# Picked one-hots of a seven-pass graph kernel written as fp8 by VectorE

### Which function is being tuned?

```python
def _sage_conv(x, src, dst, Wl, b, Wr, n_nodes):
    msgs = x[src]                                  # a row for every edge
    agg = jax.ops.segment_sum(msgs, dst, num_segments=n_nodes)
    deg = jax.ops.segment_sum(jnp.ones((src.shape[0],), x.dtype), dst, num_segments=n_nodes)
    agg = agg / jnp.maximum(deg, 1.0)[:, None]
    return agg @ Wl + b + x @ Wr

h = jax.nn.relu(_sage_conv(h, src, dst, W1l, b1, W1r, N))   # pass 0
h = jax.nn.relu(_sage_conv(h, src, dst, W2l, b2, W2r, N))   # pass 1
# passes 2 to 4: attention; passes 5 and 6: segment_max of x[src]
```

### What does the change do?

DVE writes the one-hots as fp8 (`saturate=False`, as the cast had it), in two buffers for each pass that TensorE reads and SP stores. The casts of ACT (`narrow`) and the small buffer go. The semaphore of the stores becomes one for each buffer; DVE waits on it, before it writes a buffer again, in place of waiting for the cast. SP's store of group g+3 is issued in iteration g and waits for DVE's one-hots of group g+3; before, the store of group g+2 stood there, waiting for its cast.

```diff
-        made_at = {(0, 0, 0): (bias_flat, 0), (0, 1, 0): (bias_flat, HOT),
-                   (0, 0, 1): (work, 2 * STEPS), (0, 1, 1): (work, LOW_AT + 17 * D),
-                   (1, 2, 0): (work, MORE_AT), (1, 2, 1): (work, MORE_AT + HOT)}
-        hot_made = {key: a[:, at:at + HOT].bitcast(BF16).rearrange("p (i e) -> p i e", e=P)
-                    for key, (a, at) in made_at.items()}
         KEPT_AT = NB * P // 4
+        made_at = {(0, 0): (bias_flat, 0), (0, 1): (work, 2 * STEPS),
+                   (1, 0): (work, MORE_AT), (1, 1): (work, MORE_AT + KEPT_AT)}
+        def made_flat(k, b):
+            (a, at), n = made_at[k, b], len(made(k))
+            return a[:, at:at + n * KEPT_AT].bitcast(F8).rearrange("p (u n) -> p u n", u=n)
+        hot_made = {(k, u, b): made_flat(k, b)[:, i, :].rearrange("p (i e) -> p i e", e=P)
+                    for k, b in made_at for i, u in enumerate(made(k))}
...
                 if g - 2 >= PICK_FROM:
-                    v.wait_ge(s_small, made_number(k, g - 2, len(made(k)) - 1) + 1)
+                    v.wait_ge(s_kept[g % 2], source_loads(k, g - 2))
...
-                                              tile_no[:, t0:t1, :], ALU.is_equal)
+                                              tile_no[:, t0:t1, :], ALU.is_equal, saturate=False)
...
-                        if made(k) and PICK_FROM <= g + 2 < GROUPS:
-                            narrow(k, g + 2)
...
-            def narrow(k, g):
-                for i, u in enumerate(made(k)):
-                    act.wait_ge(s_onehot, made_number(k, g, i) + 1)
-                    if i == 0 and made_group(k, g):
-                        act.wait_ge(s_kept, 16 * made_group(k, g))
-                    act.copy(hot_small[:, i, :], hot_made[k, u, g % 2].rearrange("p i e -> p (i e)"), saturate=False)\
-                        .then_inc(s_small, 1)
...
-                    if made(k) and PICK_FROM <= g + 2 < GROUPS:
-                        keep(k, g + 2)
+                    if made(k) and g + 3 < GROUPS:
+                        keep(k, g + 3)
                     if kept(k) and PICK_FROM + 2 <= g + 3 < GROUPS:
                         sp.wait_ge(s_pick, pick_number(k, g + 1, len(kept(k)) - 1) + 1)
                         load_kept(k, g + 3)
...
-                sp.wait_ge(s_small, made_number(k, g, n - 1) + 1)
-                sp.dma_start(kept_hots[first:first + n].rearrange("u p n -> p u n"), hot_small[:, 0:n, :])\
-                    .then_inc(s_kept, 16)
+                sp.wait_ge(s_onehot, made_number(k, g, n - 1) + 1)
+                sp.dma_start(kept_hots[first:first + n].rearrange("u p n -> p u n"), made_flat(k, g % 2))\
+                    .then_inc(s_kept[g % 2], 16)
```

More of the change, by code:

```diff
@@ L230, in gnn_kernel @@
         tile_no = h_flat[:, 0:NB * P // 2].bitcast(BF16).rearrange("p (i e) -> p i e", e=P)
-        hot_small = h_flat[:, NB * P // 2:NB * P].bitcast(F8).rearrange("p (u n) -> p u n", u=2)
         tile_base = sb("tile_base", [P, 1])
@@ L326, in gnn_kernel, with made @@
         columns_turned = work[0:PICKED // 2, columns_at:columns_at + 2 * P].rearrange("p (a e) -> p a e", a=2)
-        HOT = NB * P // 2
-        made_at = {(0, 0, 0): (bias_flat, 0), (0, 1, 0): (bias_flat, HOT),
-                   (0, 0, 1): (work, 2 * STEPS), (0, 1, 1): (work, LOW_AT + 17 * D),
-                   (1, 2, 0): (work, MORE_AT), (1, 2, 1): (work, MORE_AT + HOT)}
-        hot_made = {key: a[:, at:at + HOT].bitcast(BF16).rearrange("p (i e) -> p i e", e=P)
-                    for key, (a, at) in made_at.items()}
-        KEPT_AT = NB * P // 4
+        def made(k):
+            return MADE.get(k, [])
+        KEPT_AT = NB * P // 4
+        made_at = {(0, 0): (bias_flat, 0), (0, 1): (work, 2 * STEPS),
[5 more added lines that the diff above has]
+                    for k, b in made_at for i, u in enumerate(made(k))}
         def kept_flat(k, b):
@@ L418, in gnn_kernel @@
         s_onehot = sem("pick_onehots_made")
-        s_small = sem("pick_onehots_narrowed")
-        s_kept = sem("pick_onehots_stored")
+        s_kept = [sem(f"pick_onehots_stored_{b}") for b in range(2)]
         s_back8 = [sem(f"pick_onehots_loaded{b}") for b in range(2)]
@@ L439, in picks @@
             return PICKS[k] if k in PICKS and g >= PICK_FROM else 0
-        def made(k):
-            return MADE.get(k, [])
         def kept(k):
@@ L1031, in run_pass @@
                     if made(k):
-                        v.wait_ge(s_kept, 16 * (made_group(k, GROUPS - 1) + 1))
+                        for g in (GROUPS - 2, GROUPS - 1):
+                            v.wait_ge(s_kept[g % 2], source_loads(k, g))
                 else:
@@ L1824, in store_rows @@
                     load_sources(k, PICK_FROM + 2)
+                    keep(k, PICK_FROM)
                 if kept(k):
-                    sp.wait_ge(s_kept, 16 * made_group(1 if k == 1 else 2, PICK_FROM))
+                    for g in (GROUPS - 2, GROUPS - 1):
+                        sp.wait_ge(s_kept[g % 2], source_loads(0 if k == 1 else 1, g))
                     sp.wait_ge(s_vec, MARK[f"parts{k}"])
```

### What does the profiler show before the change?

The page is one execution under the profiler, slowest core; times in us unless marked ns, Lnnn a source line. Parts: engine busy times, 40 slices in busy tenths (PEclk is TensorE's granted clock), DMA queues, the critical chain, the costliest instruction groups (busy, mean ns, idle before and its releaser), DMA issues.

```text
span 6944.6 us, 50187 instructions
## 1 busy us (share of the span) xinstructions
PE 2905.2 (42%) x16167; PEld 1697.0 (24%) x16167; DVE 4652.1 (67%) x4805; ACT 3559.7 (51%) x3315; POOL 4901.6 (71%) x5138
## 2 busy tenths in 40 slices
PE   4666668898700000010000010000015999779996
PEld 2333334555400000000000000000013555445554
DVE  7666666777677888778888868888875444344443
ACT  6777756777444444424444424444444554444553
POOL 6766657777577777667777747777755777677776
PEclk8888879999855555555555555555557999889997
DMA  4544535666455555455555535555533666556664
GB/s 142 164 162 155 165 128 188 210 212 210 152 162 170 165 168 168 146 163 168 170 163 168 168 121 168 168 164 168 171 104 126 210 208 210 174 167 212 207 210 153
DMA packets 393806, 1182.41 MB, mean 170 GB/s; under 512 B 97482, under 2 KB 134650, under 8 KB 393651
## 3 DMA queue, kind: packets, MB, share of 16 engines
q1 hardware_dynamic: 187319, 670.76, 27.1%
q0 software_dynamic: 206336, 510.27, 25.4%
HBM read 711.86 MB, written 478.42 MB: 171 GB/s over the span
## 4 chain that ended last, share of the span: by engine, by line
POOL 60%; issue 24%; ACT 8%; DVE 5%; DMA 2%; PE 1%; DVEq 0%; POOLq 0%; SPq 0%; ACTq 0%
POOL arena L1949 60%; ACT outs L1446 3%; ACT H L1461 2%; ACT arena L1424 1%; ACT banks_ps L1429 1%; DVE arena L773 1%; PE banks_ps L1585 1%; DVE outs L757 0%; DVE work L926 0%; DVE bn_st L585 0%; PE banks_ps L1562 0%; ACT banks_ps L1430 0%; ACT H L1293 0%; DMA arena<-table,src_i 0%; DVE banks_ps L922 0%
## 5 line engine op out<-in xcount | busy, mean ns | idle before, releaser
L1949 POOL DMA_INDIRECT arena<-table,src_i x4894 | 4674.0, 955 | 1765.4 <-issue 1573.3
L1625 PE MATMUL pair_ps<-arena,work 128*128 128x384 bf16 x13500 | 2331.8, 337 | 461.8 <-DVE arena L773 342.3
L757 DVE TENSOR_TENSOR_SCAN outs<-arena,banks_ps 128x1920 f32<-128x1920 f32 x224 | 930.5, 4154 | 1321.5 <-ACT banks_ps L1430 1321.5
L1625 PEld LDWEIGHTS pair_ps<-arena,work 128*128 128x128 fp8e4 (+1 forms) x13500 | 1350.0, 101 | 1436.7 <-issue 625.6
L1597 PE MATMUL pair_ps<-ident,tails 128*128 128x128 f32 x9 | 2.7, 438 | 3107.9 <-DVE tails L1044 3107.9
L1446 ACT COPY outs<-outs 128x1792 f32<-128x1792 f32 (+1 forms) x228 | 732.6, 3215 | 493.6 <-DVE outs L757 493.6
L1597 PEld LDWEIGHTS pair_ps<-ident,tails 128*128 128x128 f32 x9 | 1.5, 211 | 3110.1 <-DVE tails L1044 3110.1
L926 DVE TENSOR_TENSOR_SCAN work<-work,banks_ps 128x1920 f32<-128x1920 f32 x168 | 697.7, 4153 | 5.8
L1308 ACT ACTIVATE LD<-DE 128x112 f32<-128x112 f32 x168 | 49.8, 296 | 1163.0 <-DVE DE L880 1163.0
L871 DVE TENSOR_TENSOR pair_ps<-pair_ps,arena 128x1792 f32<-128x1792 f32 x168 | 341.4, 2032 | 452.0 <-DMA arena<-table,src_i 452.0
L1429 ACT COPY banks_ps<-arena 128x1792 f32<-128x1792 f32 x224 | 370.5, 1654 | 363.1 <-DMA arena<-table,src_i 362.7
(11 more groups left out here) (245 smaller groups left out, 3030.0 us busy)
## 6 DMA issues: line engine op xcount, KB each, us to landing
rows_plain<-outs SPq DMA_DIRECT2D x220, 896.0 KB, 4.2
rows_att<-outs SPq DMA_DIRECT2D x165, 1008.0 KB, 4.2
work<-kept_hots SPq DMA_DIRECT2D x108, 1200.0 KB
arena<-table,src_i POOLq DMA_INDIRECT x4894
kept_hots<-H SPq DMA_DIRECT2D x54, 800.0 KB, 6.8
work<-kept_hots SPq DMA_DIRECT2D x54, 800.0 KB
kept_hots<-H SPq DMA_DIRECT2D x54, 400.0 KB, 6.9
qchunks<-qtable SPq DMA_DIRECT2D x3, 3136.0 KB, 15.0
```

Source lines behind the costliest of these rows:

```text
L757: v.tensor_tensor_scan(sums_plain, decay_plain, msg, 0.0, *ops).then_inc(s_agg, 1)
L1625: ins = pe.matmul(pick_bank[u], hot[:, t, :], parts3[:, :, t, :], start=t == 0, stop=t == NB - 1)
L1949: pool.indirect_dma_start(dst, None, tab, bass.IndirectOffsetOnAxis(ap=idx, axis=0))\
```

### What were the times without the change?

| | us |
|---|---|
| median of 3 runs (6945.73 to 6951.76) | 6951.71 |
| the profiled execution's own time | 6946.23 |
| its span | 6944.6 |
| busy in the span: PE 42%, DVE 67%, ACT 51%, POOL 71% | |
| all ACT casts to fp8: 108 + 54, each about 2.86 | 306.0 + about 154 |
| all gathers on POOL, 4894 of 0.955 | 4674.0 |
| store of the one-hots in pass 0, from issue to landing (median) | 6.8 |
| store of a group's sums, from issue to landing (median) | 4.2 |

### What happened to the run time?

New time over old: 1.003, so close to no change.

| | before | after |
|---|---|---|
| median of 12 runs each, us | 6949.49 | 6970.88 |
| ratio of after to before, 95% interval | | 1.003 (1.0021 to 1.0039) |
| span of the profiled execution, us | 6944.6 | 6968.7 |
| start of the first table store behind pass 0, us | 1001.6 | 996.2 |
| start of the first table store behind pass 1, us | 1870.0 | 1894.9 |

The kernel became 21 us slower. The periods are the mean distance between the starts of DVE's sums scan, groups 5 to 50 of each pass. The store times split the difference of the two spans: pass 0 with its surroundings gained 5.4 us, pass 1 lost 30.3 us (868.4 to 898.7), and all that follows took the same (5074.6 and 5073.8 us). The groups in the middle of pass 0 gained 0.26 us each; its first scan began 3.8 us later (72.8 for 69.1), since DVE makes its first one-hots ahead of it, and that took part of the gain.

A forecast was written before the change was run, and what follows sets the result against it. The prediction took the small-buffer loop to bound pass 0, then POOL after the change, with pass 1 already at POOL's pace. Pass 0's some 52 us, pass 1's cost and some us back gave 6951.7 less 50, 6902 us; range 6886 to 6932.

The forecast's parts named there:

- The loop in pass 0: Pass 0: casts wait for the previous group's store through the single small buffer, setting 16.1 us a group; the change removes this.
- the 52 us forecast: Pass 0's forecast gain: 16.1 less 15.1 us a group, times 54 groups, some 52 us.
- The 16.1 us: Pass 0's time a group before the change, read from 875 us for 654 gathers, 12 to a group.
- the 91.1 us of waiting: Pass 0: idle time of ACT's casts waiting for the store of the group before, read as 91.1 us in 48 groups.
- POOL as the next bound, at 15.1 us: Pass 0 after the change: twelve gathers at pass 1's pace of 1.258 us each take 15.1 us a group.
- DVE's price: One-hot instructions slow from 493 to 815 ns; 3.2 us more a group in pass 0, about 14.1 us, still below POOL.
- "Some us back" on POOL: Passes 0 and 1: gathers may lose the little lengthening that DVE's fast mode gives them, returning some us.
- Pass 1: Already at POOL's pace, so its removed cast gives nothing; DVE's added work and SP's later load cost 0 to 10 us.
- The counter-case: Pass 1's one-hots, store, load, picks loop closes at 14.8 us, costing 45; pass 0 at 15.9; 6985 us; slower 0.06.

### Why was the prediction wrong?

**Main cause.** While DVE makes one-hots it reads two sources in SBUF, and a gather that POOL starts in that time is held until the running DVE instruction ends. The change made that instruction longer, 0.82 us for 0.49, and the gathers under it went from 0.94 us for most (mean 1.01) to 1.17 us for most (mean 1.21). In the sum the same 4894 gathers kept POOL busy for 95 us more. With the one-hots' second source moved to PSUM, and nothing else, every gather under them took 0.94 to 0.96 us again and the changed kernel took 6878.3 us beside 6959.5 of the kernel before. With bf16 output and no other part of the change, but instructions as long, the kernel took 6993.9 us beside 6959.5, with the same lengthened gathers; there pass 1 took 903.8 us with the second source in SBUF and 863.6 us with the same f32 source in PSUM, at the same length of instruction. The sum closes: in pass 0 the change gained 78.5 us by the loop that it opened and lost all but 5.4 of them to held gathers, and in pass 1 it lost 30.3 us to them.

The Trainium skill, "SBUF — State Buffer", section "Who interferes with whom", says that a DVE instruction with two inputs in SBUF contends with a GpSimd instruction that reads SBUF, and that one with at most one SBUF input, outside modes that an instruction with two tensor sources lacks, does not. The runs agree: 1.17 us with two, 0.94 with one. The same section of the Trainium skill tells of a probe in which such an instruction did not stall a DMA that GpSimd issued, and infers a reason. Here it does stall the indirect gathers, and the measurement decides.

**The loop in pass 0.** The prediction said that the casts, waiting for the store of the group before, close a loop of 16.1 us a group that the change would open. That was right as a mechanism, and it was worth more than the 52 us forecast: with undisturbed gathers on both sides, the change brought a group from 16.6 to 15.0 us and pass 0 down by 78.5 us. One turn of it before the change:

```profile
501.21 5.62 ACT L1461 CAST H<-bias 128x3200 fp8e4<-128x3200 bf16 x2 [3.60 <-DMA kept_hots<-H]
...
506.74 3.28 ACT L1446 COPY outs<-outs 128x1792 f32<-128x1792 f32 x1
...
510.05 0.32 SPq L1836 DMA_DIRECT2D rows_plain<-outs  x1
...
510.88 0.87 SPq L1859 DMA_DIRECT2D kept_hots<-H  x1
...
517.87 5.62 ACT L1461 CAST H<-work 128x3200 fp8e4<-128x3200 bf16 x2 [3.86 <-DMA kept_hots<-H]
```

SP issues the store of the one-hots behind that of the sums, so ACT's layout of the sums lies in the loop as well. Two of the prediction's readings were off here. The 16.1 us came from all gathers of a window in which POOL ran ahead at first (140 in the first fifth, 127 in the last); by the scans it was 16.7. And the 91.1 us of waiting belong to one of the two one-hot buffers, 24 groups; with the other buffer it was 182.1 us in 48 groups, 3.8 us a group.

**POOL as the next bound, at 15.1 us.** POOL did become the bound, but this step failed by its size: it took the pace of a gather, 1.258 us, from a stretch in which DVE's instructions were short, and carried it over to one in which they are long. It measured 1.369 us a gather, so 16.4 us a group. Nearly all of the gain was given back, and 5.4 us of it was left; with undisturbed gathers the group took 15.0 us, next to the forecast.

**DVE's price.** The estimate of 815 ns for an fp8 output, from the slope of the f32 instructions, was right: 823 ns in pass 0. DVE's time stayed below POOL's, also as said. DVE's price was counted as DVE's alone, and its effect on POOL was left out. The Trainium skill's "DVE: opcode table, instruction layouts, handler registers and perf-mode slots", section "Perf-mode slots", asks for 2-byte operands, the output among them, in the faster two-source mode; 823 ns for the fp8 output and 490 for the bf16 one agree.

**"Some us back" on POOL.** The prediction saw in the trace that gathers under the one-hots were a little longer, laid it to DVE's faster rate, and expected it to vanish at the slower one. This is the step where the sign was wrong. There was little to get back, 4.8 us in pass 1 (868.4 before, 863.6 with the second source in PSUM), and the change added 30.3 in place of it. The lengthening goes by the length of an instruction at either rate: with each bf16 one-hot in one instruction of 1.82 us, at the fast rate, pass 1 went from 13.9 to 14.8 us a group, and with each fp8 one-hot in one of 3.48 us, pass 0 went from 16.4 to 20.0.

**Pass 1.** It was to stay within 10 us and lost 30.3. Right was that POOL set it already, so that the cast that went gave nothing: with undisturbed gathers pass 1 took 863.6 us before the change and 863.8 after it. For the same reason each lengthened gather went straight to the end: about 0.5 us a group, 54 times.

**The counter-case** named a slower pass 1 by a loop of store, load and picks. The side was right and the way was not: TensorE waited less for the loaded one-hots (15.2 us for 63.0 before), and with the order of store and load unchanged and only DVE's source moved, pass 1 came to 13.8 us a group.

### What carries over to other kernels?

Where GpSimd's indirect gathers set the pace, a DVE instruction with both sources in SBUF costs them time by its own length, also where DVE has time to spare. Cost such an edit on GpSimd too: count the gathers that start under these instructions, and let each end about 0.8 us after the instruction that it met. To avoid it, put one source in PSUM; the PSUM source cost DVE nothing here (814 ns for 817 with the same source in SBUF). Short instructions hold less (0.49 us before), but no run tried fp8 one-hots in shorter pieces. A bound's pace is taken from a stretch in which its neighbours do what they will do after the change; it isn't a constant of the engine.

### What did the runs show of the hardware?

- A gather on GpSimd takes 0.94 us by itself, and 1.17 us in the median under fp8 or f32-sourced one-hot instructions of 0.82 us with both sources in SBUF, in step with every second one of them (1.47 us for 2 x 0.736). Under instructions of 3.48 us all but one take 3.1 to 4.3 us. With one source in PSUM none of 959 gathers under such instructions of 0.81 us took over 0.96 us.
- A held gather ended 0.82 us (median) after the end of the DVE instruction that it met, with instructions of 0.49, 0.82, 1.82 and 3.48 us alike.
- Under bf16 instructions 0.41 us apart gathers mostly keep their 1.25 us from start to start (166 of 248 at 1.0 us or less). Three of those distances make 1.23 us, so that each gather may ask again as an instruction ends; this reading is argued from the numbers, and no run varied the distance finely enough to show it.
- An equality of 640 columns takes 0.82 us with an fp8 output and bf16 sources, and with a bf16 output and one f32 source in SBUF (0.817) or PSUM (0.814); only bf16 throughout takes 0.49 us.
